# GpSimd instead of DVE adds the bias to x in the first 22 of 64 phases of a fused graph-convolution and two-expert FFN kernel

### What is the reference?

```python
deg = adj.sum(-1); d = where(deg != 0, deg, 1) ** -0.5
a = d[:, :, None] * adj * d[:, None, :] + max(alpha, 1e-10) * eye(128)
x = x + (a @ layernorm(x)) @ W.T + b            # first layer: graph convolution
xn = layernorm(x) * gamma + beta
top2 of (xn @ Wr + br) over 8 experts, softmax of the two gives their weights w
y = sum over the two of w_e * (gelu(xn @ W1[e] + b1[e]) @ W2[e] + b2[e])
out = x + y
```

### What does the change do?

A bound `ALONE` = 4 x 3 + 11 - 1 = 22 is added. For the phases below it the bias add is left out of DVE's program and put into GpSimd's: that of phase 0 after the constants and ahead of the second `degree_pow`, that of phase `k + 1` at the head of GpSimd's phase `k`. Its waits are the same as on DVE: x has landed, and the residual of phase `k - 2`, which read the same buffer, is done. From phase 22 on DVE adds as before.

```diff
+        ALONE = N * FIRST + BEGIN - 1
@@ gpsimd
+            def add_bias(k):
+                s = k // N
+                g = slice(D * (k % N), D * (k % N + 1))
+                if k == 0:
+                    pool.wait_ge(small_loaded, SMALL_LOADS)
+                pool.wait_ge(x_loaded[s % NL][D * (k % N) // HT], 16 * (s // NL + 1))
+                if k >= 2:
+                    pool.wait_ge(x1_ready, k - 1)
+                nc.gpsimd.tensor_tensor(xbe[:, k % 2, :, 0:P], xt[:, s % NL, g, :],
+                                        bias_bc[:, None, :].broadcast_to([P, D, P]), ALU.add).then_inc(xb_ready, 1)
...
             nc.gpsimd.iota(pad_rows[:, TOK:TOK + 1].bitcast(U32), [[0, 1]], base=SKIP, channel_multiplier=0).then_inc(pad_ready, 1)
+            add_bias(0)
             degree_pow(1)
             sent = 0
             for k in range(KP + 4):
+                if k + 1 < ALONE:
+                    add_bias(k + 1)
                 s = (k - 7) // N
                 if k % N == 0 and s >= 0:
                     scatter(s, range(SOON))
@@ vector
+                if k == ALONE:
+                    dve.wait_ge(xb_ready, ALONE)
...
-                if k < KP:
+                if ALONE <= k < KP:
                     add_bias(k)
```

### What did one profiled run look like?

One profiled execution on the slowest core, in us unless ns is written; L12 is line 12 of the kernel. 1 busy time (PEld: TensorE's weight loads), 2 busy tenths in 40 slices (PEclk: granted clock), 3 DMA queues, 4 the chain that ended last, 5 costly groups with the idle time before them and its releaser, 6 DMA issues. The chain is left out here.

```text
span 564.5 us, 16018 instructions
## 1 busy us (share of the span) xinstructions
PE 486.2 (86%) x3834; PEld 455.3 (81%) x3834; DVE 376.7 (67%) x1912; ACT 388.6 (69%) x1635; POOL 360.8 (64%) x379
## 2 busy tenths in 40 slices
PE   5787767588899899989899999986979999999990
PEld 4655655478799799989899998875978999999980
DVE  2658888976899789887899988666333444444440
ACT  2667777558698778878698987654555666676660
POOL 0704888854878788878878787777743444444441
PEclk9677787869899999999899999989998999999996
DMA  8919433187999899899997969797998787977400
GB/s 230 233 52 243 141 116 114 44 246 232 310 280 317 272 304 320 244 319 283 311 291 254 306 195 305 232 319 233 288 294 264 224 237 215 284 234 232 119 3 7
DMA packets 113060, 129.07 MB, mean 229 GB/s; under 512 B 15730, under 2 KB 75537, under 8 KB 112968
## 3 DMA queue, kind: packets, MB, share of 16 engines
q1 hardware_dynamic: 103120, 110.30, 66.6%
q0 software_dynamic: 9088, 17.60, 8.7%
q10 hardware_dynamic: 760, 0.15, 0.1%
HBM read 105.97 MB, written 23.84 MB: 230 GB/s over the span
## 5 line engine op out<-in xcount | busy, mean ns | idle before, releaser
L446 POOL DMA_INDIRECT out_dram<-o,xj x156 | 154.1, 988 | 103.6 <-DVE o L885 74.0
L605 ACT ACTIVATE h<-H,wj 128x128 f32<-128x128 f32 x512 | 146.5, 371 | 52.6 <-PE H L1059 51.6
L438 POOL DMA_INDIRECT pair_lists<-x1e,row_no x128 | 125.1, 977 | 56.6 <-issue 31.3
L1059 PE MATMUL H<-xjT,wj 128*128 128x128 f32 x1024 | 140.0, 281 | 0.0
L1081 PE MATMUL Y<-wj,h 128*128 128x128 f32 x1024 | 139.4, 280 | 0.0
L1059 PEld LDWEIGHTS H<-xjT,wj 128*128 128x128 f32 x1024 | 129.2, 198 | 0.0
L1081 PEld LDWEIGHTS Y<-wj,h 128*128 128x128 f32 x1024 | 128.6, 197 | 0.6
L882 DVE SCALAR_TENSOR_TENSOR o_part<-Y,xj 128x128 f32<-128x128 f32 x156 | 54.4, 349 | 92.9 <-PE Y L1081 74.4
L571 ACT ACTIVATE squares<-x1e 128x128 f32<-128x128 f32 x128 | 50.6, 403 | 36.2 <-DVE x1e L733 36.0
L896 DVE TENSOR_SCALAR xs_j<-xj 128x128 f32<-128x128 f32 x156 | 46.1, 296 | 37.7 <-DMA xj<-pair_lists 37.7
L1019 PE MATMUL UB<-V,xT 128*128 128x146 f32 x256 | 49.7, 321 | 12.9 <-ACT xT L536 12.3
(11 more groups left out here) (148 smaller groups left out, 770.1 us busy)
## 6 DMA issues: line engine op xcount, KB each, us to landing
wj<-w_table SPq DMA_DIRECT2D x256, 289.0 KB
xj<-pair_lists SPq DMA_DIRECT2D x156, 70.0 KB
xt<-in_x_dram SPq DMA_DIRECT2D x32, 256.0 KB, 5.4
at<-in_adj_dram SPq DMA_DIRECT2D x32, 256.0 KB, 5.7
out_dram<-o,xj POOLq DMA_INDIRECT x156
pair_lists<-x1e,row_no POOLq DMA_INDIRECT x128
pair_lists<-pad_rows SPq DMA_DIRECT2D x29, 70.0 KB, 3.3
W_raw<-in_L_ffn_W_dram SPq DMA_DIRECT2D x1, 1024.0 KB, 8.3
```

The source lines that it names most:

```text
L438: nc.gpsimd.indirect_dma_start(out=lists[:, :], out_offset=bass.IndirectOffsetOnAxis(ap=row_no[:, p, t:t + 1], axis=0), in_=x1e[:, p, t, : ...
L446: nc.gpsimd.indirect_dma_start(out=out_rows, out_offset=bass.IndirectOffsetOnAxis(ap=xj[:, j % NX, TOK:TOK + 1].bitcast(U32), axis=0), in_ ...
L605: last = nc.scalar.activation(h[:, j % 2, i, c, :], H[j % 2][:, n * P:(n + 1) * P], ACT.Gelu, bias=b1_of(j, i, c))
L1059: last = nc.tensor.matmul(H[j % 2][:, n * P:(n + 1) * P], w1_of(j, i, c), xjT[:, j % 2, :], start=True, stop=True)
```

### How fast was the old version?

| | |
|---|---|
| median of three runs | 563.39 us (561.5 to 565.04) |
| profiled execution, own time | 566.2 us |
| its span in the trace | 564.5 us |
| busy: PE, DVE, ACT, GpSimd | 86%, 67%, 69%, 64% |
| the bias adds on DVE | 64, 418 ns each, from 16.6 to 359.4 us; 22 of them up to 104.5 us |
| busy from 77 to 92 us: PE, DVE, ACT, GpSimd | 10.45, 12.51, 10.82, 12.56 of 15 us |
| idle time of GpSimd ahead of its scatters, 61 to 106 us | 5.5 us "issue" in 18 times, 0.7 us for DVE's row numbers in 3 |
| idle time of GpSimd from 47.55 to 54.06 us | 6.52 us, until DVE's first row numbers |

### What happened to the run time?

The edit cost 3.6% of the run time.

The change makes the kernel slower: 583.46 us median (579.47 to 584.99, 4 runs) against 562.44 us (560.8 to 565.04, 4 runs), a ratio of 1.0359 (95% interval 1.0321 to 1.0398). Measured once more beside the experiments it took 581.99 us against 563.05 us, ratio 1.0338 (1.0285 to 1.0391). The first median lies 0.5 us above the predicted range of 570 to 583 us, the second inside it; both are above the 577 us that was forecast. The profiled execution took 583.95 us, its span is 582.2 us.

A forecast was written before the change was run, and what follows sets the result against it. The prediction took GpSimd, not DVE, to set the pace where the change acts. Its terms, 5 us (start) + 1.5 (first scatter) + 7.2 (three stages), summed to 13.7 us more, giving 577 us, 8 times in 10 between 570 and 583 us.

The forecast's parts named there:

- That GpSimd is the full engine and DVE does not hold it up: Where the change acts, GpSimd sets the pace, idling only 0.23 us of 14.84 us a stage; DVE has slack.
- The reading of 0.23 us a stage as idle time for DVE's row numbers: Between one stage's first scatter and the next, GpSimd idles 0.23 us for DVE's row numbers, subtracted from each stage's added work.
- The start: Phases 0 and 1: adds behind constants and second power put phase 1's residual at 31.1 against 26.08, 5 us late.
- Three stages: Three full stages, four adds of 0.65 us each: 2.6 us a stage less 0.2 us idle, 7.2 us in all.
- The first scatter behind an add that waits for a residual: Phase 8: the residual runs about 1.1 us after the row numbers, so the first scatter slips by about 1.5 us.
- The step that failed: Three full stages treated alike: each gains four adds of 0.65 us less 0.2 us idle, with no further residual wait counted.
- That nothing gives the delay back later: Later phases are unchanged and tied in a fixed order, so the summed 13.7 us is kept to the end.

### Why was the prediction right in its mechanism and too small in its size?

The main cause is that GpSimd, not DVE, set the pace of the stages in which it scatters rows to the lists, and the change put its work there. Before, GpSimd's own program filled a stage of 14.84 us. With the change a stage takes 17.73 us, 2.9 us more, which is four adds of 0.726 us. It is shown by a kernel in which DVE kept all its adds and GpSimd made 14 spare ones of the same size, whose result nothing reads: it took 7.4 us more than the kernel before (571.69 against 564.26), with stages of 17.7 and 17.8 us. The rest is a late start (two adds that stand behind other GpSimd work) and scatters that wait behind an add.

- That GpSimd is the full engine and DVE does not hold it up: right. DVE was relieved of 22 adds, and it waited longer instead (10.6 us for GpSimd's bias ahead of the residuals). The reading of 0.23 us a stage as idle time for DVE's row numbers (the places of a stage's rows in the lists) was wrong: they were ready at 83.67 us, 0.05 us ahead of the end of GpSimd's power, so GpSimd had no slack there. But DVE's chain was almost as long, and no run shows what work taken off GpSimd would have given.
- The start, forecast at 5 us because the adds of phases 0 and 1 stand behind GpSimd's constants and its second power: right. The residual of phase 1 started at 31.21 us, where 31.1 was worked out, 5.1 us late. Up to the first row numbers the delay was 5.3 us (57.58 us, against 52.32 us with the first two adds left on DVE); DVE's lighter program made up 1.0 us of it, which leaves the 4.2 us of the sum below. With only phases 0 to 7 on GpSimd the kernel took 5.0 us more; with only the first two adds taken back to DVE it took 6.0 us less than the change.
- Three stages, forecast at 7.2 us by an add of 0.65 us: low. The add took 0.726 us, and nearly none of it went into the 0.23 us, since GpSimd still spent 0.17 us of issue time ahead of the first scatter of a stage. Three times 2.9 us is 8.7 us.
- The first scatter behind an add that waits for a residual, forecast at 1.5 us: it measured 2.1 us (the first scatter 6.35 us late, the row numbers 4.2 us).
- The step that failed was to take all later stages as alike, with no wait for a residual in any of them. In the fourth stage DVE counts the expert tiles between the row numbers and the residual (from 110.52 to 113.89 us). Before, the scatters needed only the row numbers, and the counting was hidden behind them. Now GpSimd idled 2.61 us ahead of its add, and the stage took 20.15 us, 2.4 us above its neighbours. Most of the 2.61 us comes from the counting having become longer, 3.37 us against 1.71 us before (98.41 to 100.12 us), while two of GpSimd's adds ran beside it. Had it kept its length, GpSimd would have idled about 0.95 us (an estimate, 2.61 less 1.66 us). With the add moved behind the first four scatters that stage took 17.5 us, and the first tile came 3.1 us earlier than with the change, the counting being as long (3.35 us).
- That nothing gives the delay back later: right. From the first tile to the end it is 449.2 us before and 449.7 us after.

The terms as the trace has them are 4.2 + 2.1 + 8.7 + 2.4 = 17.4 us, against 17.2 us at the first tile and 17.7 us between the two spans. The medians differ by 21.0 us in the first measurement and 18.9 us in the second. Between 17.7 and 21.0 lie 3.3 us, and they come from which executions were profiled: that of the kernel before took 566.2 us, 3.8 us above its median, that of the change 583.95 us, 0.5 us above its own. The 18.9 us lie 1.5 us above the sum, within the interval of that ratio (16.0 to 22.0 us). From the first tile to the end the profiled executions of all these kernels range from 445.2 to 449.7 us. How much of the total the order of add and scatters costs stays open within that: 3.1 to 3.75 us by the first tile, 6.0 us by the medians.

### What carries over to other kernels?

Before work is moved to an engine, read how long that engine idles in one period of the stage concerned, not its share of the whole span: at 64% busy over the span GpSimd had 0.23 us idle in 14.84, and that was no slack. Compare the end of what the engine waits for with the end of its own last instruction, since a wait can be named where there was none. Then read what stands ahead of and behind the new place in a fixed program: work put at the head of a phase makes all behind it wait for what it waits for, so a wait that was harmless (a scatter that needed only the row numbers) turns into one on the whole chain of the other engine. Check each stage that has an extra step on that chain, since one period is not all of them, and there look at how long the other engine's instructions take beside the moved ones.

### What had not been expected of the hardware

DVE's short instructions became longer where GpSimd's adds ran beside them. The counting of tiles (from `pend_i` to the last of `sums`) took 1.71 us in the kernel before and with only phases 0 to 7 on GpSimd, both without a GpSimd add beside it. In the six other traces, which have such adds, the counting took 3.05 to 3.37 us. In three of them (the change, its repeat, and the add behind the scatters) one cast of 128x28 elements took 1.82 to 1.84 us and not 0.18 us, and it ended within 0.04 us of the end of GpSimd's two adds (112.78 and 112.74 us in the change). The kernel with the spare adds differs from the kernel before in them alone: there the counting took 3.24 us, and two of DVE's own bias adds, the ones beside a spare add and the power behind it, took 1.31 and 1.32 us and not 0.42 us. So GpSimd's adds slowed DVE here. No run took apart why, or which instructions it touches.

With only phases 8 to 21 on GpSimd, the engine stood still for 6.54 us ahead of its first scatter, from 54.43 to 60.97 us, while every value that it waits for was ready by 52.3 us. The DMA engines were busy in over 90% of most of that stretch. Three packets of the queues of kind "instruction" fell into 54 to 61 us, but so did three in the kernel before, which scattered in that stretch with gaps of 0.31 us at most. A kernel that differs in where DVE hands over (the first two adds on DVE only) had 0.27 us there. The cause stays open.
